# The order of the carried chunk in the attention turns of a transformer block

### What does this kernel compute?

```python
D, HEADS, DH = 128, 16, 64                     # x: (4, 512, 128) float32
def ffn0(x):    # ternary weights
    return relu(x @ q(W1).T + b1) @ q(W2).T + b2
def attn(x, Wq, Wk, Wv, Wo):                   # per batch and head, causal
    q, k, v = heads(x @ Wq), heads(x @ Wk), heads(x @ Wv)
    sim = where(causal, -max, q @ k.T * DH ** -0.5)
    return merge(softmax(sim) @ v) @ Wo        # the first attention also multiplies by sigmoid(x @ Wg)
def moe(x):                                    # 8 experts, the top 2 of each token
    topv, topi = top_k(x @ Wg + bg, 2); w = softmax(topv)
    xs = x * w[..., None]
    return x + sum over e of where(topi == e, (silu(xs @ W1[e]) * (xs @ W3[e])) @ W2[e], 0)

x = x + 0.5 * ffn0(layernorm(x))
x = x + attn0(rmsnorm(layernorm(x)))
x = x + 0.5 * ffn0(layernorm(x))
x = x + 0.5 * moe(layernorm(x))
x = x + attn1(layernorm(layernorm(x)))
x = x + 0.5 * moe(layernorm(x))
```

### What does the change do?

In each turn that carries a chunk, the chunk's matmuls come ahead of the projection of v on TensorE, its high half ahead of the copy of the probabilities (`p_high`) and of v on ScalarE, and its low half (or the reading of the routing logits) ahead of the second maxima on VectorE; the rest of the routing step stands behind those maxima. In turns 1 to 3 of each attention the last maxima of the turn before stand behind the projections of q and k (`maxima(2, m - 1)`), on TensorE and VectorE.

```diff
--- before.py
+++ after.py
@@ -1071,18 +1071,19 @@
                         output_high()
                     if s is not None:
                         exps(1)
+                    if kind == "turn":
+                        turned_x(n, c)
+                    if kind == "up":
+                        hidden_high(1, n, c)
+                    if kind == "gate":
+                        gate_exp(c)
+                    if s is not None:
                         if last:
                             p_high_last(1)
                         else:
                             p_high()
                     if p is not None:
                         v_high()
-                    if kind == "turn":
-                        turned_x(n, c)
-                    if kind == "up":
-                        hidden_high(1, n, c)
-                    if kind == "gate":
-                        gate_exp(c)
                     if s is not None:
                         exps(2)
                     if last:
@@ -1247,13 +1248,17 @@
                 gs = gates[:, TPC * c:TPC * (c + 1), :]
                 v_.tensor_scalar(gs, gs, 1.0, None, ALU.add).then_inc(s_g_one, 1)
 
-            def route(m, c):
+            def route_logits(m, c):
 
                 dve.wait_ge(s_r_ps, NCH * m + c + 1)
                 lg = logits[:, TPC * c:TPC * (c + 1), :]
                 src = ps[:, route_bank(m, c), TPC * EXPERTS * c:TPC * EXPERTS * (c + 1)]
                 v_.tensor_scalar(lg, src.rearrange("p (t e) -> p t e", t=TPC), 1.0 / W_UP, None, ALU.mult
                                  ).then_inc(s_r_lg, 1)
+
+            def route_top(m, c):
+
+                lg = logits[:, TPC * c:TPC * (c + 1), :]
                 dve.wait_ge(s_r_lg, NCH * m + c + 1)
                 step(v_.tensor_tensor(lg, lg, bgate[:].unsqueeze(1).broadcast_to([P, TPC, EXPERTS]), ALU.add))
                 for t in range(TPC * c, TPC * (c + 1)):
@@ -1326,7 +1331,7 @@
                 def body(t):
                     p, m, s, v, o, z = items(t)
 
-                    def maxima(u):
+                    def maxima(u, m):
                         j = base + m
                         dve.wait_ge(s_mx_ps, 3 * j + u + 1)
                         if j == 0 and u == 0:
@@ -1409,8 +1414,10 @@
                     if p is not None and projections_too:
                         q_low()
                         k_low()
+                        if 0 < t <= LAGS[3]:
+                            maxima(2, m - 1)
                     if m is not None and maxima_too:
-                        maxima(0)
+                        maxima(0, m)
                     if t == ITEMS + 3:
                         index_half(a, 0)
                         weight_sets(a, 0)
@@ -1422,8 +1429,6 @@
                         add_out()
                     if t == ITEMS + 1:
                         ranks_half(a, 0)
-                    if m is not None and maxima_too:
-                        maxima(1)
                     if kind == "turn":
                         turned_x(n, c)
                     if kind == "up":
@@ -1433,7 +1438,11 @@
                     if kind == "gate":
                         gate_one(c)
                     if kind == "route":
-                        route(n, c)
+                        route_logits(n, c)
+                    if m is not None and maxima_too:
+                        maxima(1, m)
+                    if kind == "route":
+                        route_top(n, c)
                     if t == ITEMS:
                         chosen_half(a, 0)
                         hot_half(a, 0)
@@ -1451,8 +1460,8 @@
                     if t == ITEMS + 1:
                         rows_half(a, 0, 1)
                         places_half(a, 0, 1)
-                    if m is not None and maxima_too:
-                        maxima(2)
+                    if m is not None and t >= LAGS[3]:
+                        maxima(2, m)
                     if a == 0 and t == 0:
                         gate_low()
                     if t in STATS[a]:
@@ -1648,11 +1657,13 @@
                         stats(3, 3)
                         turned_x(3, 2)
                     if t == 7:
-                        route(0, 2)
+                        route_logits(0, 2)
+                        route_top(0, 2)
                     if t == 9:
                         turned_x(3, 3)
                     if t == 10:
-                        route(0, 3)
+                        route_logits(0, 3)
+                        route_top(0, 3)
                     routed(0, t - 11)
                     if t in (23, 25, 27, 29):
                         x_halved(3, 0, (t - 23) // 2)
@@ -1670,7 +1681,8 @@
                     if t == 2:
                         turned_x(5, 3)
                     if t == 3:
-                        route(1, 3)
+                        route_logits(1, 3)
+                        route_top(1, 3)
                     routed(1, t - 4)
                     if t in (24, 26, 28, 30):
                         x_halved(5, 1, (t - 24) // 2)
@@ -1965,24 +1977,26 @@
                     if p is not None and projections_too:
                         project_q()
                         project_k()
+                        if 0 < t <= LAGS[3]:
+                            maxima(2, m - 1)
                     if s is not None:
                         scores(1)
                     if m is not None and maxima_too:
-                        maxima(0)
+                        maxima(0, m)
                     if z is not None:
                         project_out()
+                    filled()
                     if p is not None and projections_too:
                         project_v()
-                    filled()
                     if s is not None:
                         scores(2)
                     if m is not None and maxima_too:
-                        maxima(1)
+                        maxima(1, m)
                     if v is not None:
                         outputs(0)
                         outputs(1)
-                    if m is not None and maxima_too:
-                        maxima(2)
+                    if m is not None and t >= LAGS[3]:
+                        maxima(2, m)
                     if t == ITEMS:
                         pe.wait_ge(s_v_lo, base + ITEMS)
                         ranks_half(a, 0)
```

### What does the profiler show before the change?

One profiled execution on the slowest core, in us unless ns is written; L12 is line 12 of the kernel. 1 busy time (PEld: TensorE's weight loads), 2 busy tenths in 40 slices (PEclk: granted clock), 3 DMA queues, 4 the chain that ended last, 5 costly groups with the idle time before them and its releaser, 6 DMA issues.

```text
span 978.4 us, 32967 instructions
## 1 busy us (share of the span) xinstructions
PE 847.4 (87%) x12648; PEld 598.8 (61%) x12648; DVE 787.3 (80%) x2498; ACT 642.5 (66%) x1119; POOL 741.2 (76%) x685
## 2 busy tenths in 40 slices
PE   5788989888888776999996889999999985899994
PEld 3446666566656555776773556666766765576673
DVE  6878989879788876897776779798989987696773
ACT  6767878677766553766774657666676764466662
POOL 6769999979987773677663699797888885677772
PEclk9999999999999997999997999999999999899997
DMA  5122432432135231122312022232222322212232
GB/s 156 51 60 45 83 88 40 89 82 56 40 45 120 50 41 36 59 50 50 92 42 63 19 45 41 47 58 46 56 51 51 52 56 40 60 47 51 95 69 85
DMA packets 123516, 58.92 MB, mean 60 GB/s; under 512 B 106978, under 2 KB 112866, under 8 KB 123364
## 3 DMA queue, kind: packets, MB, share of 16 engines
q1 hardware_dynamic: 116128, 43.68, 21.2%
q0 software_dynamic: 5888, 12.07, 4.9%
q10 hardware_dynamic: 1348, 1.05, 0.3%
HBM read 22.44 MB, written 9.18 MB: 32 GB/s over the span
## 4 chain that ended last, share of the span: by engine, by line
PE 57%; DVE 22%; POOL 9%; issue 6%; ACT 5%; DMA 2%; SPq 0%; POOLq 0%; DVEq 0%; ACTq 0%
PE ps L1910 8%; PE ps L1731 7%; DVE ps L1339 7%; PE ps L1732 6%; PE ps L1733 6%; POOL arena L829 5%; PE ps L2138 4%; PE ps L1884 3%; PE ps L1943 2%; PE ps L2151 2%; PE ps L2150 2%; PE ps L2152 2%; PE ps L1944 2%; PE ps L1945 2%; DVE arena L1339 1%
## 5 line engine op out<-in xcount | busy, mean ns | idle before, releaser
L829 POOL TENSOR_TENSOR arena<-arena 128x1024 f16<-128x1024 f32 x190 | 346.0, 1822 | 89.7 <-ACT arena L1025 79.6
L1017 ACT ACTIVATE arena<-ps,lift 128x1024 f32<-128x1024 f32 (+1 forms) x192 | 187.9, 979 | 161.3 <-PE ps L1920 152.7
L1339 DVE CUSTOM_DVE_ANT_0 ps<-ps,mask_qk 128x512 f32<-128x512 f32 (+3 forms) x512 | 238.9, 519 | 28.0 <-PE ps L1884 27.1
L1943 PE MATMUL ps<-arena 128*128 128x65 f16 x1280 | 127.8, 195 | 45.5 <-DVE arena L1230 14.2
L1910 PE MATMUL ps<-arena 64*128 64x512 f16 (+3 forms) x1536 | 149.6, 300 | 11.4 <-ACT arena L1017 11.2
L1943 PEld LDWEIGHTS ps<-arena 128*128 128x128 f16 x1280 | 115.9, 97 | 61.9 <-DVE arena L1230 15.5
L880 POOL DMA_INDIRECT arena<-x_rows,arena x92 | 90.9, 989 | 57.5 <-PE ps L2113 22.1
L1944 PE MATMUL ps<-arena 128*128 128x64 f16 x1280 | 127.0, 193 | 0.0
L1945 PE MATMUL ps<-arena 128*128 128x65 f16 x1280 | 126.6, 193 | 0.0
L888 POOL DMA_INDIRECT y_rows<-arena x92 | 91.0, 989 | 43.5 <-issue 22.8
L1945 PEld LDWEIGHTS ps<-arena 128*128 128x128 f16 x1280 | 117.5, 98 | 0.0
(11 more groups left out here) (283 smaller groups left out, 2612.3 us busy)
## 6 DMA issues: line engine op xcount, KB each, us to landing
stage<-in_L_ffn_W SPq DMA_DIRECT2D x4, 1024.0 KB, 6.0
arena<-y_rows SPq DMA_DIRECT2D x14, 256.0 KB, 3.8
x_rows<-XN SPq DMA_DIRECT2D x8, 256.0 KB, 2.3
arena<-x_rows,arena POOLq DMA_INDIRECT x92, 2.7
y_rows<-arena POOLq DMA_INDIRECT x92, 2.3
stage<-in_L_attn_Wkv SPq DMA_DIRECT2D x2, 512.0 KB, 8.1
arena<-arena SPq DMA_TRANSPOSE x64, 2.3
T<-arena SPq DMA_TRANSPOSE x64, 3.4
```

The lines of the kernel that those rows point to most:

```text
L829: g.tensor_tensor(PL[:, b, :, cols], P32[:, :, cols], PH[:, b, :, cols], ALU.subtract).then_inc(s_pl, 1)
L1017: a_.activation(P32[:, :, UNIT_AT[u]:UNIT_AT[u] + UNIT_W[u]], ps[:, 4:6, 0:UNIT_W[u]], ACT.Exp, bias=lift[:]).then_inc(s_ex_p, 1)
L1339: v_.tensor_tensor_reduce(ps[:, 2 + x, at:at + w], ps[:, 2 + x, at:at + w], mask_qk[:, CH - w:CH], 1.0, NEG, ALU.add, ALU.max, accum_out=M ...
L1943: mm(ps[:, bank, c:c + DH + 1], ph_, VH[:, r, k, x, 0:DH + 1], start=(k == 0), stop=False)
```

### How long did it take before?

| | |
|---|---|
| time, median of 3 | 981.59 us (981.19 to 983.82) |
| the profiled execution: its own time / its span | 980.19 us / 978.4 us |
| TensorE (PE) busy | 847.4 us, 87% |
| VectorE (DVE) busy | 787.3 us, 80% |
| GpSimd (POOL) busy | 741.2 us, 76% |
| ScalarE (ACT) busy | 642.5 us, 66% |
| chain that ended last | PE 57%, DVE 22%, POOL 9%, issue 6%, ACT 5% |
| L829, POOL, low half of the probabilities | x190, 346.0 us busy, 89.7 us idle before it, 79.6 of them until ACT L1025 |
| L1943, PE, outputs | x1280, 127.8 us busy, 45.5 us idle before it |
| L1339, DVE, maxima | x512, 238.9 us busy |

### What did the forecast say?

The prediction took TensorE's outputs waiting for the chunk's low half on VectorE as what holds up attention turns: about two thirds of 36.6 us, 24 us, would go, so 981.6 - 24 gives 958 us, range 947 to 972.

### What happened to the run time?

New time over old: 0.9743, so faster.

The changed kernel takes 957.08 us (953.75 to 961.13, 5 runs) against 981.59 us: ratio 0.9743, 95% interval 0.9705 to 0.9781, so faster by 24.5 us at the medians. The profiled executions differ by 23.1 us (955.3 us of span against 978.4 us).

The account below looks back on a forecast made before the run.

Parts of the forecast that it names:

- this wait: In both attentions, TensorE's last outputs wait for the chunk's low half on VectorE: 36.6 us idle in 25 turns.
- its 1.28 us of idle time: In one examined turn, the low half would stand at about 259.4 instead of 261.7, so the whole 1.28 us goes.
- the early matmuls, the early high half and the early low half: Chunk matmuls ahead of v let ScalarE make the high half before the probabilities' copy, VectorE the low half before the second maxima.
- two thirds of four rows of waits: Of TensorE's waits of 14.2 + 12.0 + 6.4 + 4.0 = 36.6 us, about two thirds, 24 us, would be saved.
- the stretch from 60 to 180 us: Where weights are split as well, GpSimd is nearly full, 114.86 of 120 us, so this gives at most 5 us.
- turns with two chained steps or with routing: Such turns would keep part of their wait for the chunk; no separate size given.
- the first outputs cover the later maxima: In carrying turns the maxima come about 0.6 us later, which TensorE's first outputs would cover.
- the later v: In carrying turns v comes about 0.6 us later, which TensorE's first outputs would cover.
- The moved maxima of turns 1 to 3: In the filling turns of the attentions, they add at most one or two us, left out of the sum.
- The way to a slower kernel: Later copy starves GpSimd, 1.1 us in some 38 carrying turns: 981.6 + 42 - 37 = 987 us; slower by over 0.3%: 0.09.

### Why was the prediction right in the main, and which step of it was not?

**The main cause.** Many attention turns carry a chunk, a piece of a neighbouring stage's work. Before, TensorE's last outputs in such a turn stood idle until VectorE had read the chunk out of the PSUM bank that both use, and VectorE did that only after the second maxima. These waits were 43.1 us in the span and are 6.5 us now. With the chunk moved on all three engines and nothing else, the kernel took 958.85 us against 982.55 us, ratio 0.9759: nearly the whole gain. The forecast named this wait, and a typical turn went from 10.01 us to 8.66 us where its 1.28 us of idle time were to go.

**Neither half does it alone.** The forecast described the early matmuls, the early high half and the early low half as one thing. With VectorE's order alone the kernel took 972.19 us (ratio 0.9892), with TensorE's and ScalarE's alone 982.16 us (0.9999). In the first, VectorE stood idle for 0.89 us in a turn until ScalarE's high half came, and TensorE's wait for the maxima rose from 15.6 to 31.8 us over the span; in the second, the high half was ready at 213.08 us, and the low half stood behind the maxima until 215.46. Whether TensorE's order and ScalarE's are both needed beside VectorE's was not tried.

**How much lands.** The forecast took two thirds of four rows of waits, 24 us of 36.6, and 24.5 us came. The size is right, and its reasons only in part; that they balance so well is partly luck. That the stretch from 60 to 180 us, where GpSimd also splits the expert weights, can give little was right: at most 5 us were forecast there, and its eleven turns gave 2.5 us, because GpSimd is full there (116.39 us of 120); with its splitting cut in both kernels they gave 4.6 us. That turns with two chained steps or with routing would keep part of their wait was a small matter: 6.5 us of 43.1 stayed, and 3.1 us of these were waits for feed-forward blocks.

The step that missed is the one that said that the first outputs cover the later maxima. In the turn that was examined they do, but over the span TensorE's wait for the maxima grew by 5.4 us, and with the chunk alone moved by 5.5 us. The same step said it of the later v, and that held: with the chunk alone moved the wait for v's low half grew only from 3.6 to 4.2 us. It is 7.0 us in the changed kernel because of the maxima that were moved in turns 1 to 3 of each attention; with these alone it was 8.3 us. The forecast had no term for the scores' wait for ScalarE's exponentials, which grew by 5.6 us with the chunk alone moved. GpSimd has a part in that: ScalarE's own wait for GpSimd ahead of the exponentials grew from 8.2 to 15.7 us, and with GpSimd's splitting cut in the changed kernel the scores' wait fell from 12.8 to 9.6 us.

**The moved maxima of turns 1 to 3** were left out of the forecast as one or two us at most. Alone they gave 4.2 us at the medians (ratio 0.9958, interval 0.9942 to 0.9974), but not by less waiting: TensorE's waits summed to 119.3 us against 117.0 and the profiled span was only 1.2 us shorter. The executions had a higher mean granted clock (0.967 to 0.972 against 0.960 to 0.967), and whether the moved maxima brought that is open. Beside the moved chunk, nothing of them can be told: 0.9743 (0.9705 to 0.9781) with them, 0.9759 (0.9732 to 0.9785) without.

**The way to a slower kernel**, that the later copy of the probabilities starves GpSimd, did not happen: GpSimd's idle time until that copy fell from 79.6 us to 50.8 us. With TensorE's and ScalarE's order alone, in which the copy is later and the turns are as long as before, the time did not change either. The copy has slack in these turns.

**What limits these turns now.** The chain of the changed kernel gives GpSimd 28% where it had 9%, which looks like a new limit. It is shown to be one only in the early stretch of the first attention, where cutting its weight splitting gave 6.4 us. In the later turns, cutting GpSimd's work left it idle for 0.99 us a turn, and they stayed where they were (8.75 us against 8.66 us): TensorE is busy there for 96.71 us of 100. That it is TensorE's own work which sets them is the likely reading, as it recorded no wait in such a turn; a kernel with less work on TensorE was not run. The Trainium skill, in "Perfetto Trace Analysis", section "Optimization Strategy", says to look for the gaps of the limiting engine within one regime and to make what ends them start sooner; the traces agree, as closing the gap of 1.28 us on TensorE shortened such a turn by 1.35 us, and two regimes of one attention answered differently to the same cut on GpSimd.

### What carries over to other kernels?

When an engine waits for the last link of a chain across engines, look at the place of every link in its engine's list: an early start on one engine, with the other lists left as they were, here gave 10.4 us or nothing instead of 23.7 us. Read the share of the chain that ended last as one of perhaps several full engines; take work off the named one and look at the length of a turn before you believe it. Sum TensorE's waits and its busy time apart: a change of one or two parts in a thousand can lie in either.

### What did the runs show of the hardware?

GpSimd's low halves of the weights (L728) took 1.24 us each on average before (29.7 us for 24) and 1.46 us after (35.1 us for 24), with the same operands. VectorE's low half of the outputs (L1368) grew too, where it runs at the same time: 0.69 us in a turn of the kernel with VectorE's order alone, in which GpSimd's instructions overlapped it by less than 0.1 us, and 0.93 us in one of the changed kernel, where it began at 205.22 us while another instruction of GpSimd ran until 205.60. Beside it, on GpSimd (start and length in us):

```profile
205.56 1.61 POOL L728 TENSOR_TENSOR E3l<-stage,E3h 128x512 f16<-128x512 f32 x1
```

Where GpSimd works on 8 columns instead of 512, the same instruction of VectorE took 0.71 us in such a turn. Both have two operands in SBUF. In the kernel before, L728 took 1.60 us where it began 0.35 us after VectorE's (at 85.26 and 84.91 us); where it began first (at 93.89 us, VectorE's at 94.75) it kept its 1.16 us, and VectorE's took 0.85 us. The Trainium skill, in "SBUF — State Buffer", section "SBUF: two separate sides", says that a VectorE operation with two SBUF inputs and a GpSimd operation that reads SBUF take a shared pair of ports as an exclusive lock for a whole instruction. The rows agree in that the one that begins second is the longer for it; a complete exclusion, one after the other, they do not show, as both are recorded as running from 205.56 to 206.15 us. L728 costs GpSimd 5.4 us more over its 24 instructions; that all of it comes from this meeting is not shown.
